# Every second tile's first slot split in PSUM, and ScalarE's roundings reordered, in a fused CIN and MLP kernel

**Trace summary.** The page is one execution under the profiler, slowest core; times in us unless marked ns, Lnnn a source line. Parts: engine busy times, 40 slices in busy tenths (PEclk is TensorE's granted clock), DMA queues, the critical chain, the costliest instruction groups (busy, mean ns, idle before and its releaser), DMA issues.

```text
span 1031.7 us, 16824 instructions
## 1 busy us (share of the span) xinstructions
PE 1001.4 (97%) x3582; PEld 678.2 (66%) x3582; DVE 931.3 (90%) x755; ACT 909.2 (88%) x2642; POOL 893.0 (87%) x514
## 2 busy tenths in 40 slices
PE   4599999999999999999999999999999999999999
PEld 2266676676667667667666766766766666676674
DVE  4699999999999999999999999999999999999880
ACT  2589999999999999999999999999999999999983
POOL 5199999999999999999999999999999999998882
PEclk9699999999999999999999999999999999999999
DMA  7988889887888888788988878898888898888620
GB/s 227 370 285 284 288 308 321 292 280 265 280 280 317 314 282 282 267 282 289 322 304 279 278 258 289 305 319 290 279 277 264 293 314 314 267 295 290 199 58 1
DMA packets 101715, 283.96 MB, mean 275 GB/s; under 512 B 16497, under 2 KB 33649, under 8 KB 85186
## 3 DMA queue, kind: packets, MB, share of 16 engines
q1 hardware_dynamic: 96642, 279.53, 78.2%
q0 software_dynamic: 4096, 4.20, 2.1%
q10 hardware_dynamic: 960, 0.03, 0.1%
HBM read 241.77 MB, written 8.39 MB: 242 GB/s over the span
## 4 chain that ended last, share of the span: by engine, by line
PE 94%; DMA 2%; POOL 1%; ACT 1%; SPq 1%; issue 0%; DVE 0%; ACTq 0%; DVEq 0%; POOLq 0%
PE out L643 60%; PE out L606 20%; PE out L623 11%; PE out L612 1%; POOL z_lo L333 1%; DMA s<-x_dram 1%; PE f L666 1%; SPq L250 1%; DMA z4p<-x_dram 1%; DMA emb<-in_tables,idx 0%; POOL emb L313 0%; ACT junk L395 0%; DMA off<-in_offsets 0%; ACT junk L402 0%; DMA x_dram<-emb 0%
## 5 line engine op out<-in xcount | busy, mean ns | idle before, releaser
L333 POOL TENSOR_TENSOR z_lo<-z,z_hi 128x1024 fp32r<-128x1024 f32 x320 | 760.4, 2405 | 82.3 <-ACT z_hi L414 80.9
L520 DVE TENSOR_TENSOR z<-s,f 128x2048 f32<-128x2048 f32 (+1 forms) x192 | 369.9, 1926 | 1.0
L414 ACT ACTIVATE z_hi<-z 128x2048 fp32r<-128x2048 f32 (+1 forms) x192 | 318.7, 1660 | 47.6 <-DVE z L520 47.4
L643 PE MATMUL out<-z_hi,w_hi 128*128 128x512 f32 x896 | 356.0, 397 | 0.9 <-POOL z_lo L333 0.9
L643 PE MATMUL out<-z_lo,w_hi 128*128 128x512 f32 x896 | 355.0, 396 | 0.0
L643 PE MATMUL out<-z_hi,w_lo 128*128 128x512 f32 x896 | 354.8, 396 | 0.0
L606 PE MATMUL out<-z,w0x 128*128 128x512 f32 x512 | 236.7, 606 | 14.8 <-issue 7.9
L643 PEld LDWEIGHTS out<-z_hi,w_hi 128*128 128x128 f32 x896 | 169.0, 189 | 54.2 <-issue 15.0
L533 DVE TENSOR_TENSOR z<-s,f 128x1024 f32<-128x1024 f32 x128 | 154.4, 1219 | 46.1 <-PE out L606 35.5
L643 PEld LDWEIGHTS out<-z_hi,w_lo 128*128 128x128 f32 x896 | 168.9, 189 | 40.7 <-issue 0.5
L643 PEld LDWEIGHTS out<-z_lo,w_hi 128*128 128x128 f32 x896 | 168.9, 188 | 40.3
(11 more groups left out here) (67 smaller groups left out, 449.0 us busy)
## 6 DMA issues: line engine op xcount, KB each, us to landing
s<-x_dram SPq DMA_DIRECT2D x128, 1024.0 KB, 8.0
s<-x_dram SPq DMA_DIRECT2D x128, 512.0 KB, 6.0
hid<-hid SPq DMA_DIRECT2D x128, 256.0 KB, 6.3
x<-x_dram SPq DMA_DIRECT2D x64, 256.0 KB, 4.2
x_dram<-emb SPq DMA_DIRECT2D x64, 128.0 KB, 6.4
x4p<-x_dram SPq DMA_DIRECT2D x128, 64.0 KB, 2.2
z4p<-x_dram SPq DMA_DIRECT2D x128, 64.0 KB, 2.2
emb<-in_tables,idx_now POOLq DMA_INDIRECT x120, 5.5
```

Source lines behind the costliest of these rows:

```text
L333: nc.gpsimd.tensor_tensor(z1_lo[:, s, :, :], z1[:, k, :, :], z1_hi[:, s, :, :].bitcast(F32), ALU.subtract).then_inc(lo_pool_done, 1)
L414: nc.scalar.activation(z1_hi[:, a:a + n, :, :], z1[:, k:k + n, :, :], ACT.Copy).then_inc(hi_pool_done, 1)
L520: nc.vector.tensor_tensor(dst, s1[:, mt % 2, j:j + n, :].unsqueeze(2).broadcast_to([P, n, 2, N]), f1[:, :, :].unsqueeze(1).broadcast_to([P ...
L643: last = nc.tensor.matmul(out1[:, model % 2, :], w[:, s, h, :], z[:, s, h, :], start=False, stop=(j == C1 - 1 and h == 1 and n == 2))
```

**Old kernel.**

- time, median of 3 runs: 1034.45 us (1033.77 to 1035.32)
- profiled execution: 1033.57 us, span 1031.7 us
- granted TensorE clock, mean: 0.99
- busy: TensorE: 1001.4 us (97%)
- busy: VectorE: 931.3 us (90%)
- busy: ScalarE: 909.2 us (88%)
- busy: GpSimd: 893.0 us (87%)
- chain that ended last: 94% on TensorE: L643 60%, L606 20%, L623 11%

**Task.**

```python
def _cin_layer(h, x0, W, b):
    bsz, H, d = h.shape
    M = x0.shape[1]
    z = jnp.einsum('bhd,bmd->bhmd', h, x0).reshape(bsz, H * M, d)
    out = jnp.einsum('bcd,oc->bod', z, W) + b[None, :, None]
    return jax.nn.relu(out)
out0 = _cin_layer(inputs, inputs, W0, b0)          # 32 x 32 products, 128 outputs
next_hidden = out0[:, :half, :]                    # half = 64
direct0 = out0[:, half:, :]
direct1 = _cin_layer(next_hidden, inputs, W1, b1)  # 64 x 32 products, 128 outputs
result = jnp.concatenate([direct0, direct1], axis=1)
z = jnp.sum(result, axis=-1)
...
h = jnp.concatenate([z, dense_ctx], axis=1)
h = jnp.maximum(h @ W_top1 + b_top1, 0.0)
h = jnp.maximum(h @ W_top2 + b_top2, 0.0)
y = h @ W_top3
```

**Change tried.** In every odd tile the product of slot 0 goes into the PSUM tile `zv`; ScalarE rounds it, VectorE subtracts, and TensorE takes it in three passes for each half. Even tiles keep slot 0 in full float32. The arrays of the split get room for slot 0, and its weight is kept in both forms. ScalarE now rounds slot 6 (group 4) as the last work of a tile's own step; slot 7 (group 5) is rounded after the hidden layer, in even steps after the sums of layer 0 and the pair's copy as well. The factor of the next tile in `f0` is copied further down: after groups 1 and 2, and in even steps after the sums of layer 1.

```diff
--- before.py
+++ after.py
@@ -35,7 +35,6 @@
 NE = sum(kind == "exact" for kind, _ in GROUPS)
 GROUPS_OF_HALF = [sum(slots[0] < C1 // 2 for _, slots in GROUPS), GN]
 NP, NV, NG = len(POOL_SLOTS), len(VEC_SLOTS), len(POOL_GROUPS)
-NS = C1 - NE
 
 
 def dlrm_tower(nc, dense, ids, offsets, table, Wt1, bt1, Wt2, bt2, Wt3, W0, b0, W1, b1, eye, out):
@@ -73,8 +72,8 @@
         w0x = sb("w0x", [P, 4, P])
         w04 = sb("w04", [P, 2, P], F32R)
         w1x = sb("w1x", [P, NE, 2, P])
-        w1_hi = sb("w1_hi", [P, NS, 2, P], F32R)
-        w1_lo = sb("w1_lo", [P, NS, 2, P], F32R)
+        w1_hi = sb("w1_hi", [P, C1, 2, P], F32R)
+        w1_lo = sb("w1_lo", [P, C1, 2, P], F32R)
         ws = sb("ws", [P, F // 2])
         ws_hi = sb("ws_hi", [P, F // 2], F32R)
         b0_sb = sb("b0_sb", [P, 1])
@@ -91,8 +90,8 @@
         z04 = sb("z04", [P, N], F32R)
         z1x = sb("z1x", [P, NE, 2, N])
         z1 = sb("z1", [P, NP, 2, N])
-        z1_hi = sb("z1_hi", [P, NS, 2, N], F32R)
-        z1_lo = sb("z1_lo", [P, NS, 2, N], F32R)
+        z1_hi = sb("z1_hi", [P, C1, 2, N], F32R)
+        z1_lo = sb("z1_lo", [P, C1, 2, N], F32R)
         junk = sb("junk", [P, 2, TB, D])
 
         z_flat = z1[:, :, :, :].rearrange("p a k n -> p (a k n)")
@@ -162,9 +161,11 @@
         hi0_done = sem("hi0_done")
         hi_pool_done = sem("hi_pool_done")
         hi_vec_done = sem("hi_vec_done")
+        hi_first_done = sem("hi_first_done")
         lo0_done = sem("lo0_done")
         lo_pool_done = sem("lo_pool_done")
         lo_vec_done = sem("lo_vec_done")
+        lo_first_done = sem("lo_first_done")
         prod0_done = sem("prod0_done")
         prod1_done = sem("prod1_done")
         hid_done = sem("hid_done")
@@ -327,7 +328,7 @@
                     pool.wait_ge(idx_copied, i + 1)
 
                 def low(k):
-                    s = POOL_SLOTS[k] - NE
+                    s = POOL_SLOTS[k]
                     g = [n for n in range(NG) if POOL_SLOTS[k] in GROUPS[POOL_GROUPS[n]][1]][0]
                     pool.wait_ge(hi_pool_done, NG * (i - LAG) + g + 1)
                     nc.gpsimd.tensor_tensor(z1_lo[:, s, :, :], z1[:, k, :, :], z1_hi[:, s, :, :].bitcast(F32),
@@ -374,8 +375,9 @@
             for j in range(C1):
                 act.wait_ge(transposed, 3 + j // 2)
                 src = w_of(j).rearrange("p (c n) -> p c n", n=P)
-                dst = w1x[:, j, :, :] if j < NE else w1_hi[:, j - NE, :, :]
-                nc.scalar.activation(dst, src, ACT.Copy).then_inc(w_hi_done, 1)
+                if j < NE:
+                    nc.scalar.activation(w1x[:, j, :, :], src, ACT.Copy).then_inc(w_hi_done, 1)
+                nc.scalar.activation(w1_hi[:, j, :, :], src, ACT.Copy).then_inc(w_hi_done, 1)
             act.wait_ge(b_in, 16 * 3)
 
             def fixed1(t, model):
@@ -405,7 +407,7 @@
 
             def high(t, model, g):
                 kind, slots = GROUPS[g]
-                a, n = slots[0] - NE, len(slots)
+                a, n = slots[0], len(slots)
                 act.wait_ge(mult1_done, GN * t + g + 1)
                 if model > 0:
                     act.wait_ge(prod1_done, C1 * (t - 1) + slots[-1] + 1)
@@ -415,37 +417,52 @@
                 else:
                     nc.scalar.activation(z1_hi[:, a, :, :], zv[:, :, :], ACT.Copy).then_inc(hi_vec_done, 1)
 
+            def high_first(t, model):
+
+                act.wait_ge(mult1_done, GN * t + 1)
+                if model > 1:
+                    act.wait_ge(prod1_done, C1 * (t - 2) + 1)
+                nc.scalar.activation(z1_hi[:, 0, :, :], zv[:, :, :], ACT.Copy).then_inc(hi_first_done, 2)
+
             def body(i, model):
                 t, mt = i - LAG, model - LAG
-                if mt >= 1:
-                    high(t - 1, mt - 1, 4)
-                    high(t - 1, mt - 1, 5)
+                pair = model % 2 == 0
                 if mt >= 0:
                     fixed1(t, mt)
-                if model < TILES and model % 2 == 0:
+                if model < TILES and pair:
                     fixed4(i)
                 if 1 <= model <= TILES:
                     hidden(i - 1, model - 1)
-                    sums0(i - 1)
-                if model < TILES and model % 2 == 0:
-                    act.wait_ge(mult4_done, i + 2)
-                    if model > 0:
-                        act.wait_ge(prod0_done, 3 * i)
-                    nc.scalar.activation(z04[:, :], f0[:, :], ACT.Copy).then_inc(hi0_done, 2)
+                if pair:
+                    if 1 <= model <= TILES:
+                        sums0(i - 1)
+                    if model < TILES:
+                        act.wait_ge(mult4_done, i + 2)
+                        if model > 0:
+                            act.wait_ge(prod0_done, 3 * i)
+                        nc.scalar.activation(z04[:, :], f0[:, :], ACT.Copy).then_inc(hi0_done, 2)
+                if mt >= 1:
+                    high(t - 1, mt - 1, 5)
+                if not pair:
+                    if mt >= 0:
+                        high_first(t, mt)
+                    if 1 <= model <= TILES:
+                        sums0(i - 1)
                 if mt >= 0:
                     high(t, mt, 1)
+                    high(t, mt, 2)
+                if mt >= 2 and pair:
+                    sums1(t - 2, mt - 2)
                 if model + 1 < TILES:
                     fixed0(i + 1, model + 1)
-                if mt >= 0:
-                    high(t, mt, 2)
-                if mt >= 2:
+                if mt >= 2 and not pair:
                     sums1(t - 2, mt - 2)
                 if mt >= 0:
                     high(t, mt, 3)
+                    high(t, mt, 4)
 
             steps(act, body)
-            for g in (4, 5):
-                high(TILES - 1, TILES - 1, g)
+            high(TILES - 1, TILES - 1, 5)
             for t in (TILES - 2, TILES - 1):
                 act.wait_ge(sum1_done, t)
                 sums1(t, t)
@@ -488,10 +505,10 @@
             last.then_inc(w0s_done, 1)
 
             def weights_low():
-                for j in range(NE, C1):
-                    dve.wait_ge(w_hi_done, 4 + j // 2 * 2)
+                for j in range(C1):
+                    dve.wait_ge(w_hi_done, 2 + NE + j // 2 * 2 + 2)
                     src = w_of(j).rearrange("p (c n) -> p c n", n=P)
-                    nc.vector.tensor_tensor(w1_lo[:, j - NE, :, :], src, w1_hi[:, j - NE, :, :].bitcast(F32),
+                    nc.vector.tensor_tensor(w1_lo[:, j, :, :], src, w1_hi[:, j, :, :].bitcast(F32),
                                             ALU.subtract).then_inc(w_lo_done, 1)
                 dve.wait_ge(dense_t_done, 1)
                 dve.wait_ge(zeroed, 2)
@@ -499,14 +516,22 @@
 
             def low(t, v):
                 dve.wait_ge(hi_vec_done, NV * t + v + 1)
-                a = VEC_SLOTS[v] - NE
+                a = VEC_SLOTS[v]
                 nc.vector.tensor_tensor(z1_lo[:, a, :, :], zv[:, :, :], z1_hi[:, a, :, :].bitcast(F32),
                                         ALU.subtract).then_inc(lo_vec_done, 1)
+
+            def low_first(t):
+                dve.wait_ge(hi_first_done, t + 1)
+                nc.vector.tensor_tensor(z1_lo[:, 0, :, :], zv[:, :, :], z1_hi[:, 0, :, :].bitcast(F32),
+                                        ALU.subtract).then_inc(lo_first_done, 2)
 
             def mult1(t, mt, g):
                 kind, slots = GROUPS[g]
                 j, n = slots[0], len(slots)
-                if kind == "exact":
+                if kind == "exact" and mt % 2 == 1:
+                    dve.wait_ge(lo_vec_done, NV * t)
+                    dst = zv[:, :, :].unsqueeze(1)
+                elif kind == "exact":
                     dst = z1x[:, j:j + 1, :, :]
                     if mt > 0:
                         dve.wait_ge(prod1_done, C1 * (t - 1) + j + 1)
@@ -557,7 +582,10 @@
                 mult1(t, mt, 1)
                 if first_of_pair:
                     low0()
-                if mt > 0:
+                if mt % 2 == 1:
+                    low_first(t)
+                    dve.wait_ge(lo_first_done, t + 1)
+                elif mt > 0:
                     dve.wait_ge(lo_vec_done, NV * t)
                 mult1(t, mt, 2)
                 dve.wait_ge(s1_in[mt % 2][1], landed(t, mt, 2, S1S))
@@ -611,12 +639,25 @@
                 pe.wait_ge(lo0_done, i + 2 - model % 2)
                 nc.tensor.matmul(out0[:, :], w04[:, model % 2, :], z04[:, :], start=False, stop=True).then_inc(prod0_done, 1)
 
-            def exact1(t, model):
+            def split(t, model, j, stop):
+                for h in range(2):
+                    passes = [(w1_hi, z1_hi), (w1_lo, z1_hi), (w1_hi, z1_lo)]
+                    for n, (w, z) in enumerate(passes):
+                        last = nc.tensor.matmul(out1[:, model % 2, :], w[:, j, h, :], z[:, j, h, :],
+                                                start=(j == 0 and h == 0 and n == 0), stop=(stop and h == 1 and n == 2))
```

(22 more changed lines are left out.)

**Effect.** The kernel now needs 0.6% less time.

The kernel with the change takes 1027.8 us (median of 4 runs, 1027.3 to 1029.08); the kernel before takes 1034.19 us beside it. The ratio is 0.994, with a 95% interval of 0.9928 to 0.9952: faster by 6.4 us. The profiled executions span 1026.0 us after and 1031.7 us before, 5.7 us apart, with a mean granted clock of 0.987 and 0.99.

A forecast was written before the change was run, and what follows sets the result against it. The prediction took TensorE to set the time in the steady loop: 1034.45 - 10.2 (slot 0 in 32 odd tiles) + 1.5 (losses at end and start) = 1025.75 us, with a range of 1023.2 to 1031.0 us.

The forecast's parts named there:

- the losses: Taken off the gain: 1.2 us at the end of the run and 0.3 us at the start, 1.5 us together.
- the loss in the loop: VectorE's drift could grow to some 6 us; with GpSimd's shorter lead for slot 7, 1.2 us lost at the run's end.
- The price of slot 0: TensorE, odd tiles: four full-precision records, 1.72 us, become six split passes, 1.40 us; 0.32 us back per tile, 10.2 us in all.
- a lead to spend: VectorE's product made at 520.98 replaces what TensorE read from 519.07 and is read only a step later, so delay is covered.
- The 0.2 us: VectorE per pair: 1.23 us more subtraction against 1.33 us idle, less 0.32 us from TensorE's shorter pair; some 0.2 us too slow.
- the larger weight split: At the kernel's start: splitting more weight was to cost 0.3 us.
- The way to slower: VectorE's round trip leaves a 0.3 us bubble per odd step; pair about 0.1 us over 30.4, about 1037.5 us; slower: chance 0.05.
- a risk for slot 7: Rounding slot 7 later, behind the sums and the pair's copy, shortens GpSimd's lead for that slot; within the 1.2 us lost.

**Why the time fell by 6.4 us, and where the forecast was off.**

**Main cause.** TensorE sets the kernel's time, and six split passes of slot 0 are 0.32 us shorter than its full-precision matmuls. With the six passes alone, and the added rounding and subtraction made for one tile only, the kernel took 1025.5 us against 1033.5 us beside it, and a pair of tiles 30.05 us against 30.37. Over 32 odd tiles that is 10.3 us, and no other gain was found: ScalarE's new order without the split took 1034.2 us and kept the pair at 30.373 us. With the whole change 4.6 us of it were lost again, so the traces are 5.7 us apart and the medians, 1027.8 and 1034.2 us, 6.4 us.

**The forecast time held by its range.** It was 1025.75 us, 2.05 us too low, within a range of 1023.2 to 1031.0 us. The gain was priced right; the losses were put at 1.5 us in all and came to 4.6, and the loss in the loop did not come about in the way forecast.

**The price of slot 0 was right.** The forecast priced four full-precision records at 1.72 us and six split passes at 1.40 us, 10.2 us for 32 odd tiles. The passes alone gave 0.323 us per odd tile. The Trainium skill, in "FP8 and Floating Point Precision", section "TensorE Precision Notes", says that true FP32 takes four passes through the array. The times are near that: one full-precision matmul takes 0.86 us, in two records of 0.43 us, and a float32r pass 0.233 us, so the one takes as long as 3.7 of the other.

**The claim that VectorE had a lead to spend failed.** The forecast had VectorE some 0.2 us per pair too slow, and a lead of a step that would cover it until the last tiles, for 1.2 us lost. Measured, the pair is 30.118 us from its first repetitions, 0.07 above TensorE's 30.05, and the loss of 1.86 us in the loop is spread evenly, so no lead was spent. The 0.2 us was mis-sized too: it set a subtraction of 1.23 us against idle times of 1.33 us. But VectorE's records overlap by some 0.09 us where it does not wait, and by the distances of starts the same three waits hold 0.37 + 0.64 + 0.59 = 1.60 us of the pair. The subtraction takes 1.25 us from start to start, and slot 0's product starts 0.11 us later behind the subtraction ahead of it (1.25 us instead of 1.14). 30.37 - 1.60 + 1.25 + 0.11 is 30.13 us, and VectorE's gapless pair is 30.11 us. A product made long before it is read is no lead by itself: VectorE's product of slot 0 starts ScalarE's gapless chain, the chain ends in slot 7's rounding and GpSimd's subtraction for it, and TensorE reads that at once (it comes 0.06 us late in the odd step read). The forecast read the buffer with the most slack, where the one with the least counts.

**What sets the pair after the change** is a loop between two engines, tied in two ways. From VectorE's product of slot 0 to its subtraction for slot 3 it is 7.93 us by VectorE's own work, and 7.93 us through ScalarE's rounding, sums and two more roundings; then 22.18 us of VectorE's work lead to the next such product. With only the subtraction narrowed to 64 columns the kernel took 1027.7 us (pair 30.126), with only the rounding narrowed 1028.2 us (30.104), with both 1025.9 us (30.05), the same pair as with TensorE's passes alone.

**The start and the end were sized too small.** The forecast had 0.3 us for the larger weight split at the start, and nothing for the first round trip or for the wait of the last tile. The weight split doesn't show: the first step with an odd tile starts at 63.25 us, where it started at 63.47 before. The start lost 1.85 us by one trace of each kernel: the first round trip falls into the filling of the pipeline, where ScalarE waits 2.17 us for slot 0's product, and one step takes 16.41 us instead of 15.18. The passes alone, with the round trip in tile 1 only, show the same (16.29 us, and 1.6 us lost at the start). The end lost 0.93 us: TensorE waits 1.58 us instead of 0.66 for the sums that free the last tile's output bank. With the added subtraction narrowed that wait is 0.98 us, and with the passes alone 0.67, so most of it comes with VectorE's whole subtraction; by which steps was not followed. With the 1.86 us of the loop that is 4.6 us of 10.3.

**The way to slower exists, but not in this order.** The forecast named a bubble in VectorE's round trip through ScalarE, with about 1037.5 us. With the same split and ScalarE's old order the kernel took 1051.7 us, 1.76% slower than before: the copy of the next factor stands between the roundings of groups 1 and 2, VectorE waits 0.41 us per pair for slot 3's rounding, and the pair is 30.86 us. With the new order, but the eight sums of layer 0 spread among the roundings of odd steps, the kernel took 1036.5 us, close to the time forecast for this way: there VectorE waits 0.18 us per pair for slot 6's rounding, and the pair is 30.43 us. The forecast treated the new order only as a risk for slot 7; it is what lets the split gain. That its worth comes from the factor copy's place is argued from the rows (8.42 us instead of 7.93 on that path, some 0.5 us of the 0.74 us by which the pair is longer); the factor copy was not moved by itself, and what VectorE waits for in the rest was not settled.

**What to carry to other kernels.**

When work moves from the engine that sets the time onto engines at 88 to 90%, price the loop, not the busy share: follow one buffer from engine to engine until it comes back to its first writer, add the gapless stretches, and compare the sum with the bottleneck's period. Relieving one of two tied paths shows nothing (here 1027.7 and 1028.2 against 1027.8 us), so a null result of one edit does not clear that path; narrow both. And an order that is neutral by itself (1034.2 us) can be worth 24 us (1027.8 against 1051.7) once another change has made the loop tight.

**What was not expected of the hardware.**

Spreading eight small sums among ScalarE's large copies made the same work longer: 6.77 instead of 6.40 us from slot 0's rounding to the factor copy. A copy of 128x1024 from PSUM was followed by the factor copy after 0.92 us (575.20 to 576.12), but by such a sum after 1.06 us (579.50 to 580.56); and the last sum ahead of a large copy took 0.41 us (576.44 to 576.85), where one sum follows another after 0.29. The Trainium skill, in "ScalarE: Activation LUTs", section "What ACT_TABLE_LOAD costs", says that back-to-back activations overlap by about 93 ns; the first pair agrees (a duration of 1.03 us and 0.92 between starts), the second does not overlap at all. The shapes alone do not decide it: a rounding of 128x2048 and one of 128x1024 from PSUM behind it start 1.95 us apart right after these sums (573.25 to 575.20) and 1.80 us apart right after the sums of layer 1 (578.95 to 580.75), both in the kernel after the change. The last sum's 0.41 us is no wait for VectorE: in the kernel after the change it is 0.43 us (572.82 to 573.25), though the product to be rounded was ready at 571.74. What causes the missing overlap stays open.
